# Norm shifts as two one-column steps, and new places for the FFN shift, the gate biases and ten other steps of an attention-and-FFN pipeline

## The edit

The shifts of the two norms, `omv[:, 7:9]`, were made by one instruction on two columns and are made by two on one column each. `gate_bias` goes from slot -4, position 11, to slot -2, position 14; `shift_halves` from the same place to slot 0, position 0. The load of `b1` gets a semaphore of its own, which `shift_bias` waits for, so that `shift_halves` and the first `hhi` wait for gamma and beta alone. The entries `r`, `b2`, `h_rstd`, `x_in`, `c_in`, `v_in` and `x_res` and, of the gates, `gmax`, `nm` and the first `fl` get other positions; `nm` stood one position ahead of the `gmax` that it waits for, and stands four behind it. The unread matmuls are 16 in place of 8 at the start, and one more every four positions up to the first unit, not up to slot -3 only: 31 more.

```diff
--- before.py
+++ after.py
@@ -27,19 +27,19 @@
 
     "T": (-4, 0), "h": (1, 3), "upd": (1, 6), "hT": (2, 6), "inter": (0, 9), "arg": (0, 11), "score": (0, 13),
 
-    "T_act": (-4, 0), "exp": (0, 11), "hn": (1, 13), "r": (1, 14), "hhi": (2, 6),
+    "T_act": (-4, 0), "exp": (0, 11), "hn": (1, 13), "r": (1, 15), "hhi": (2, 6),
 
     "hlo": (2, 7), "hint": (0, 9), "weigh": (0, 14), "hout": (1, 4), "state": (1, 6), "h_stats": (1, 5),
     "hs": (1, 7), "x1": (1, 8), "o_stats": (1, 9), "coef": (1, 12), "x_stats": (-5, 8), "q_norm": (-5, 12),
 
-    "norm": (1, 4), "b2": (1, 14), "h_rstd": (1, 6), "rstd": (1, 10), "kg": (1, 0), "decay": (0, 8), "mask": (0, 11),
-
-    "x_in": (-6, 15), "c_in": (-5, 6), "v_in": (0, 9), "x_res": (1, 2), "res": (1, 14),
+    "norm": (1, 4), "b2": (2, 0), "h_rstd": (1, 7), "rstd": (1, 10), "kg": (1, 0), "decay": (0, 8), "mask": (0, 11),
+
+    "x_in": (-6, 14), "c_in": (-5, 7), "v_in": (0, 10), "x_res": (1, 3), "res": (1, 14),
 }
 
 GATE = {
     "G1": (-1, 2), "G1_act": (-1, 2), "G2": (-1, 8), "G2_act": (-1, 9), "lf": (-1, 10), "cum": (-1, 11),
-    "gmax": (-1, 14), "nm": (-1, 13), "side_a": (-1, 14), "side_b": (0, 0), "side_c": (0, 2), "exps": (0, 3),
+    "gmax": (-1, 13), "nm": (0, 1), "side_a": (-1, 14), "side_b": (0, 0), "side_c": (0, 2), "exps": (0, 3),
     "fl": (0, 4), "rside": (0, 7), "ET": (0, 8), "fac": (0, 7),
 }
 
@@ -51,13 +51,16 @@
 }
 FIRST_GATE = {
     "G1": -13, "G1_act": -10, "G2": -10, "G2_act": -9, "lf": -5, "cum": -4, "gmax": -2, "nm": -4, "side_a": -1,
-    "side_b": -1, "side_c": 3, "exps": 2, "fl": 1, "rside": 6, "ET": 5, "fac": 3,
+    "side_b": -1, "side_c": 3, "exps": 2, "fl": 2, "rside": 6, "ET": 5, "fac": 3,
 }
 FIRSTS = 4
 
 
 W1_SLOT, W2_POS, SHIFT_POS = 1, 74, 3
-WARM = 8
+W2_STEP = 5
+WARM = 16
+
+BIAS_AT, HALVES_AT = (-2, 14), (0, 0)
 
 LAGP = 92
 LAG2 = 9
@@ -192,7 +195,7 @@
         ypsum = [pb("ypsum0"), pb("ypsum1")]
         zpsum = [pb(f"zpsum{m}") for m in range(SIDE)]
 
-        l_const, l_gw, l_bias, l_s1c = sem("l_const"), sem("l_gw"), sem("l_bias"), sem("l_s1c")
+        l_const, l_gw, l_bias, l_s1c, l_b1 = sem("l_const"), sem("l_gw"), sem("l_bias"), sem("l_s1c"), sem("l_b1")
         l_q1, l_w2 = [sem(f"l_q1_{k}") for k in range(KT)], [sem("l_w2_0"), sem("l_w2_1")]
         l_ex, l_ec = [sem(f"l_ex{k}") for k in range(EARLY)], [sem(f"l_ec{k}") for k in range(EARLY)]
         l_x, l_ctx, l_v, l_xr = sem("l_x"), sem("l_ctx"), sem("l_v"), sem("l_xr")
@@ -308,7 +311,7 @@
 
         def w2_due(s, pos, shift):
 
-            i, k = divmod(POS * s + pos - shift - W2_POS, 5)
+            i, k = divmod(POS * s + pos - shift - W2_POS, W2_STEP)
             return (i,) if k == 0 and 0 <= i < NJ else ()
 
         def shift_due(s, pos, after):
@@ -501,7 +504,7 @@
             act.dma_start(b2h[:, :], b2.rearrange("(o d) -> o d", o=1).broadcast_to([P, D])).then_inc(l_const, 16)
             act.dma_start(gcol[:, :], gamma.rearrange("(k p) -> p k", p=P), allow_slow_non_contiguous=True).then_inc(l_bias, 16)
             act.dma_start(bcol[:, :], beta.rearrange("(k p) -> p k", p=P), allow_slow_non_contiguous=True).then_inc(l_bias, 16)
-            act.dma_start(b1c[:, :], b1.rearrange("(k p) -> p k", p=P), allow_slow_non_contiguous=True).then_inc(l_bias, 16)
+            act.dma_start(b1c[:, :], b1.rearrange("(k p) -> p k", p=P), allow_slow_non_contiguous=True).then_inc(l_b1, 16)
             act.wait_ge(c_gwT, 1)
             act.activation(wg[:, 0:KT, 0:2 * NH], bankA[:, 0:KT * 2 * NH].rearrange("p (k h) -> p k h", h=2 * NH),
                            ACT.Copy, scale=8.0).then_inc(c_gcopy, 1)
@@ -558,7 +561,7 @@
                         k, hb = c % SIDE, c // SIDE
                         wait(act, s_["hT_psum"], c + 1)
                         if c == 0:
-                            act.wait_ge(l_bias, 48)
+                            act.wait_ge(l_bias, 32)
                         if k == 0:
                             wait(act, fc1_part, 4 * NJ * (hb - 1))
                         for kt in range(KT):
@@ -695,7 +698,7 @@
 
             def shift_halves():
 
-                dve.wait_ge(l_bias, 48)
+                dve.wait_ge(l_bias, 32)
                 dve.tensor_scalar(yhi[:, 0, :], w2h[:, NJ - 1, :].bitcast(F32), 0.0, None, ALU.mult)
                 dve.drain()
                 for k in range(KT):
@@ -714,6 +717,8 @@
                 turned = zpsum[q][:, :].rearrange("p (j k h r) -> p j k h r", j=KT, k=KT, h=2)
                 bt = vhalf[:, 0:KT * KT].rearrange("p (j k) -> p j k", k=KT)
                 dve.wait_ge(sh_turned, q + 1)
+                if q == 0:
+                    dve.wait_ge(l_b1, 16)
                 dve.tensor_reduce(bt, turned[:, :, :, :, 0], AX.X, ALU.add)
                 dve.drain()
                 dve.tensor_tensor(bt, bt, s1c[:, :].rearrange("p (k j) -> p j k", k=KT)[:, q * KT:(q + 1) * KT, :], ALU.mult)
@@ -844,7 +849,8 @@
                     if c >= 0:
                         wait(dve, s_["rstd"], c + LEAD + 1)
                         dve.tensor_scalar(omv[:, 6:7], rstd3[:, 1:2], 1.0, None, ALU.add)
-                        dve.tensor_scalar(omv[:, 7:9], rstd3[:, 1:3], omv[:, 0:1], -1.0, ALU.mult, ALU.mult
+                        dve.tensor_scalar(omv[:, 7:8], rstd3[:, 1:2], omv[:, 0:1], -1.0, ALU.mult, ALU.mult)
+                        dve.tensor_scalar(omv[:, 8:9], rstd3[:, 2:3], omv[:, 0:1], -1.0, ALU.mult, ALU.mult
                                           ).then_inc(s_["r_coef"], 1)
                     t = due("q_norm", s, pos)
                     if t > 0:
@@ -912,8 +918,9 @@
                         dve.tensor_copy(dec[:, :, :].rearrange("p b r -> p (b r)"), bankB[:, 3 * P:3 * P + SIDE * PR])
                         dve.drain().then_inc(s_["fac_ready"], 1)
 
-                    if pos == 11 and s == -4:
+                    if (s, pos) == BIAS_AT:
                         gate_bias()
+                    if (s, pos) == HALVES_AT:
                         shift_halves()
                     q = shift_due(s, pos, 7)
                     if q >= 0:
@@ -977,7 +984,7 @@
                     u = unit_at(s, pos)
                     if is_unit(u):
                         fc1(u, pos % 4)
-                    elif u < 0 and s < -2 and pos % 4 == 0:
+                    elif u < 0 and pos % 4 == 0:
                         warm(1)
                     q = shift_due(s, pos, 0)
                     if q >= 0:
```

## The program it belongs to

```python
x = x + mlstm(layernorm(x), ctx, ctx, igate_w, igate_b, fgate_w, fgate_b, ln_scale)
n = layernorm(x)                       # the block's own norm
h = layernorm(n) * gamma + beta        # the FFN's norm
y = silu(h @ dequant(fc1_q, fc1_scales) + fc1_bias)
x = n + 0.5 * (y @ dequant(fc2_q, fc2_scales) + fc2_bias)
```

## The kernel as it stood

| what | value |
|---|---|
| median of three runs | 1860.67 us (1855.6 to 1861.03) |
| profiled execution, its own time | 1859.04 us |
| span of the profile | 1857.3 us |
| TensorE matmul busy | 1747.9 us, 94% |
| VectorE busy | 1421.7 us, 77% |
| ScalarE busy | 1161.1 us, 63% |
| GpSimd busy | 1100.6 us, 59% |
| chain that ended last, by engine | PE 72%, DVE 12%, ACT 4%, issue 4%, DVEq 3%, POOL 3%, DMA 1% |
| lines of that chain with the smallest share that the page lists | 1% each; L847 is not among them |
| TensorE busy from 400 to 800 us | 391.49 of 400 us |

### Its profile

How to read it: one execution, slowest core, us unless ns; L and a number is a source line. 1 busy time by engine, 2 the same in 40 slices (tenths; PEclk the granted TensorE clock), 3 DMA queues, 4 the chain that set the end, 5 groups by cost and what they waited for, 6 DMA issues and landing times.

```text
span 1857.3 us, 30904 instructions
## 1 busy us (share of the span) xinstructions
PE 1747.9 (94%) x10685; PEld 1355.5 (73%) x10685; DVE 1421.7 (77%) x2865; ACT 1161.1 (63%) x2008; POOL 1100.6 (59%) x994
## 2 busy tenths in 40 slices
PE   4669899999999999999999999999999999999998
PEld 3546677777778777777777777777777777777776
DVE  3577987878877787887778788778878777777754
ACT  3456666666666666766666676666667566666554
POOL 1347776666656566555656666565665666656554
PEclk7668999999999999999999999999999999999999
DMA  4343331221212122121212213121221312111110
GB/s 134 118 121 103 97 109 45 70 80 46 86 58 86 46 80 74 45 93 58 80 52 80 69 43 100 48 84 58 70 79 41 103 46 70 62 57 58 40 46 23
DMA packets 100027, 132.70 MB, mean 71 GB/s; under 512 B 11440, under 2 KB 44272, under 8 KB 99872
## 3 DMA queue, kind: packets, MB, share of 16 engines
q1 hardware_dynamic: 96000, 130.06, 22.1%
q10 hardware_dynamic: 3872, 0.68, 0.2%
HBM read 97.14 MB, written 33.55 MB: 70 GB/s over the span
## 4 chain that ended last, share of the span: by engine, by line
PE 72%; DVE 12%; ACT 4%; issue 4%; DVEq 3%; POOL 3%; DMA 1%; ACTq 0%; POOLq 0%
PE zpsum L971 28%; PE ypsum L956 22%; PE bank L1126 6%; PE bank L1113 3%; PE bank L1101 2%; PE bank L1087 2%; PE bank L1028 2%; DVE ybuf L731 2%; POOL ybuf L440 1%; POOL ylo L423 1%; PE bank L1061 1%; DVEq L884 1%; DVE ybuf L742 1%; PE bank L1012 1%; PE bank L1006 1%
## 5 line engine op out<-in xcount | busy, mean ns | idle before, releaser
L423 POOL TENSOR_TENSOR ylo<-ybuf,yhi 128x512 fp32r<-128x512 f32 x256 | 329.8, 1288 | 424.8 <-ACT yhi L537 424.8
L956 PE MATMUL ypsum<-hhi,w 128*128 128x512 f32 x1024 | 448.9, 438 | 41.1 <-DVE vhalf L731 23.3
L971 PE MATMUL zpsum<-w2h,yhi 128*128 128x512 f32 x1024 | 402.7, 393 | 4.3 <-POOL ylo L423 4.1
L956 PE MATMUL ypsum<-hlo,w 128*128 128x512 f32 x1024 | 403.1, 394 | 0.0
L971 PE MATMUL zpsum<-w2l,yhi 128*128 128x512 f32 x1024 | 401.8, 392 | 0.0
L971 PE MATMUL zpsum<-w2h,ylo 128*128 128x512 f32 x1024 | 401.1, 392 | 0.0
L523 ACT ACTIVATE ybuf<-ypsum,b1c,s1c 128x512 f32<-128x512 f32 x256 | 198.3, 774 | 262.6 <-PE ypsum L956 163.9
L440 POOL TENSOR_TENSOR ybuf<-ybuf,vhalf 128x512 f32<-128x512 f32 x256 | 331.2, 1294 | 16.3 <-DVE vhalf L731 11.2
L956 PEld LDWEIGHTS ypsum<-hhi,w 128*128 128x128 f32 x1024 | 192.8, 188 | 145.3 <-issue 33.0
L731 DVE SCALAR_TENSOR_TENSOR ybuf<-ypsum,s1c,ybuf 128x512 f32<-128x512 f32 x256 | 190.9, 746 | 130.4 <-PE ypsum L956 76.1
L533 ACT ACTIVATE vhalf<-ypsum,s1c 128x512 f32<-128x512 f32 x256 | 174.6, 682 | 134.2 <-PE ypsum L956 133.2
(11 more groups left out here) (158 smaller groups left out, 2652.7 us busy)
## 6 DMA issues: line engine op xcount, KB each, us to landing
vaug<-in_ctx_dram SPq DMA_DIRECT2D x64, 256.0 KB, 3.6
xres<-in_x_dram SPq DMA_DIRECT2D x64, 256.0 KB, 2.6
resid_scratch<-xres SPq DMA_DIRECT2D x64, 256.0 KB, 2.0
rin<-resid_scratch SPq DMA_DIRECT2D x64, 256.0 KB, 4.5
out_dram<-rin SPq DMA_DIRECT2D x64, 256.0 KB, 2.1
xin<-in_x_dram SPq DMA_DIRECT2D x60, 256.0 KB, 2.7
cin<-in_ctx_dram SPq DMA_DIRECT2D x60, 256.0 KB, 2.7
early_x<-in_L_ffn_fc_q_dram SPq DMA_DIRECT2D x16, 256.0 KB, 4.0
```

Of the source, the lines that this page charges most:

```text
L423: pool.tensor_tensor(ylo[:, (u - 1) % YD, :], ybuf[:, (u - 1) % 2, :], yhi[:, (u - 1) % YD, :].bitcast(F32), ALU.subtract).then_inc(ylo_re ...
L956: last = pe.matmul(ypsum[k % 2][:, :], w1[:, k, j * P:(j + 1) * P], ht[:, n % 2, k, :], start=ht is hhi, stop=ht is hlo)
L971: last = pe.matmul(zpsum[m][:, :], yt, wt[:, j, :], start=j == 0 and wt is w2h and yt.tensor is yhi[:, 0, :].tensor, stop=j == NJ - 1 and ...
```

## Timing with the edit

The kernel now needs 0.8% less time.

The changed kernel takes 1844.11 us (1843.22 to 1844.27) against 1859.33 us for the kernel before beside it: a ratio of 0.992, 95% interval 0.9903 to 0.9937, or 15 us. The time lies in the range; most of the terms behind it do not hold.

What follows compares the result with a forecast made beforehand. TensorE was taken to nearly fill the time (391 of 400 us busy), with VectorE 12% of the chain that ended last. Terms of 13, 2, 3 and 3 us summed to 21 us: 1840 us, range 1816 to 1858.

Steps and rivals of the forecast that it cites:

- the split shift: VectorE, two one-column steps for the two-column shift in each of 64 chunks: 43 us less busy time, 13 us counted.
- the gate step `nm`: GpSimd's wait for `gmax`, 33.8 us in 11 groups: the later `nm` removes most of it, 2 us counted.
- the bias load: At the start, VectorE's 3.7 us wait for the bias load in `shift_halves` goes: 3 us counted.
- the clock: TensorE between 50 and 150 us, at granted clock 0.67 and 0.75: added matmuls may raise it, 3 us counted.
- the way to no change: What VectorE saves returns as waits for TensorE; within 0.3% given chance 0.15.
- The later `h_rstd` and `b2`: Risk: they hold up the next stages a fifth of a us in each of 64 chunks; part of the 1868 us slower case.
- The start: Start of the kernel: bias load wait gone, 3 us, and higher granted clock from added matmuls, 3 us.

## Review

### Why the prediction was right, and where its sum was not

The prediction gave 1840 us, 1816 to 1858, by a sum of 21 us: 13 for the split shift, 2 for the gate step `nm`, 3 for the bias load, 3 for the clock. The kernel took 1844.1 us, 15 us less than before. The direction and the size held; the main term did not. That the total came close is luck in good part: the largest term came to nothing in place, and most of what stood in its stead came from the later `b2` together with `gmax` and `nm`, of which the prediction had counted the one as a risk and the others at 2 us.

**The main cause of the 15 us is the order of the steps on VectorE and GpSimd, `gmax` and `nm` together with `b2`**, GpSimd's addition of the second FFN bias to the residual: these three entries alone gain about 10 us. All new places alone took 1849.0 us against 1860.2, a ratio of 0.9941 (0.9926 to 0.9956); `gmax`, `nm` and `b2` alone took 1851.7 against 1861.4, 0.9956 (0.9942 to 0.997). Neither part does it by itself: `gmax` and `nm` alone made the kernel slower, 1867.3 us against 1859.7, and the seven other places without them took 1861.5 us.

The reason is that four of VectorE's gate steps, on 128 columns between SBUF tensors, do not end before a GpSimd step that they meet while it runs: for the first of them 281 ns become 1,259 on average. In the kernel before, `nm` waited on GpSimd for `gmax` and was followed at once by `ylo` (the low half of a unit's activations) and `b2`, beside the two short gate steps of VectorE. With `gmax` ahead of the scores and `nm` later, GpSimd runs `ylo` earlier; if `b2` follows it, VectorE meets `b2` (1,259 ns); if `b2` stands behind the unit's sum, GpSimd is idle just then, the steps take 281 and 352 ns, and the second half of the unit's sum starts 1.0 us sooner. The Trainium skill says this in the page "SBUF — State Buffer", section "Who interferes with whom": a VectorE instruction in a mode that uses both ports, or with two SBUF inputs against a GpSimd step that reads SBUF, takes turns with GpSimd, and whichever issues second fully blocks. The trace agrees where the order is clear: in the kernel before, the second of the short gate steps started 0.19 us behind `ylo` and ended 0.13 us behind its end, 1.21 us long and not 0.35.

This tells why neither part works alone; most of the gain lies in other slots. The slot with the gate steps is 0.7 us longer with `gmax` and `nm` alone, 0.9 us longer with the seven other places alone, and with both only 0.12 us shorter than before, as the cast behind the short steps then meets the unit's sum (1,364 ns, before 465). In the fourth slot of each group of four, the later `b2` lets GpSimd reach a unit's sum 0.8 us earlier, and frees a VectorE step on eight columns that had met it, 0.49 us before and 0.16 after; that slot is 0.2 us shorter. With these three entries moved that makes 2.8 us over twelve groups in the trace, against 1.5 us over eleven for the slot with the gate steps. A further 4.2 us of the 14.8 us that the trace of the whole change gains lie in two slots, at about 160 and 1630 us, in which the granted clock of the kernel before fell to 0.50 (1.2 GHz) for some us while that of the changed kernel stayed full (2.4 GHz); with the three entries alone the same two slots gain 4.2 us too. The second of these falls is in none of the five traces with the later `b2` and in all five without; how the order of the steps leads to it is open, and so is the gain of about 2 us behind the last such slot.

**The split shift was counted at 13 us and is worth 2.5 us alone and nothing in place.** Alone it took 1857.7 us against 1860.2, 0.9987 (0.9976 to 0.9998). The changed kernel with the two-column shift put back took 1842.9 us, 0.9906 (0.9889 to 0.9923), against 0.992 (0.9903 to 0.9937) with the split. The saving itself was read nearly right: 972 ns became 408, where 304 were foretold. The step that failed is the share on the path. The shift was not listed on the chain that ended last, whose list ends at 1%, 19 us, and the prediction took that limit for its share; the chain holds 0.14 us of it. VectorE is freed early in a slot, and then waits for fc1's result: 88.3 us in 1,200 where it was 61.6. What the split does give, 0.27 us in the fourth slot of each group, goes with the same eight-column step, which then meets GpSimd's sum only at its end (0.16 us for 0.49). The later `b2` frees that step as well, so the two do not add. The prediction had named this, VectorE's saving returning as waits for TensorE, as the way to no change.

**The later `h_rstd` and `b2` were named as a risk, a fifth of a us more in each of 64 chunks.** The seven other places alone did cost time, 1861.5 us against 1859.7, but by 0.9 us in the slot with the gate steps alone; the fourth slot of a group got 0.2 us shorter, and the other two kept their lengths.

**`nm` was counted at 2 us as idle time of an idle engine.** What was missed is that GpSimd's idle time matters by when it falls, since VectorE is slowed by GpSimd's work and not by its waits: with its wait gone and `b2` left in place the kernel was 7.7 us slower.

**The start was counted at 6 us and measured 2.9 alone** (1857.3 us against 1860.2, 0.9982, 0.997 to 0.9994). The bias load was rightly on the path: it ended at 21.3 us in the chain, and with the start changed alone the first chunk is 3 us earlier. The granted clock between 50 and 100 us went from 0.67 to 0.75 of the full 2.4 GHz, a mean of stretches at either level, with the whole change and with the start alone; but the unread matmuls, 39 more in all, stand in the chain themselves, with 8.5 of its first 75 us, where they had 1.3. In the whole change 5.1 us are gained up to chunk 8, more than the start's own 1.9 us and the new places' 1.1 us there. Both parts alone lose time at chunk 5, 1.6 and 2.1 us, and the whole change loses 1.5 us there, so that they do not simply add. Load and matmuls were not separated, and why the start loses 1.6 us at chunk 5 is open.

Not tried alone: `b2`, `r`, `x_res` and the three loads. With `h_rstd` alone the kernel took 1857.4 us against 1861.4 (0.998, 0.9971 to 0.999). Its trace gains 1.7 us in the slots of chunks 29 to 32, the last ones of four sequences, which update no state; the rest, 2.7 us gained at chunk 7 and 1.6 us lost behind chunk 34, goes with falls of the granted clock that one of the two traces has and the other has not.

### What to carry to other kernels

Before pricing a shorter or moved step on one of two engines that take turns, lay their timelines side by side: the length of a step depends on what the other engine runs beside it, and removing a wait may only move a long step onto a short one. A line's share of the chain that ended last is not the price of shortening it: here 0.14 us of the chain stood against 19 us assumed and 2.5 us measured, since a shorter step also moves what runs beside it. What it gives is set by the wait that ends next behind it, and two parts of a change that remove the same wait do not add. Look at the granted clock before giving the gain of a slot to the order of its steps. Measure moves of several steps in pairs, not only one by one: here two that lose 8 us and 2 us win 11 us together.

### What the runs showed of the hardware

A shift on two columns took 220 ns in the slot with the gate steps, with GpSimd idle, and 1.20 us beside a GpSimd step, and one on one column 0.20 us beside the same step: the mean of the one-column steps is 204 to 205 ns wherever they stand, so that they do not wait for GpSimd's step to end. The next step, on 512 columns, does. VectorE and GpSimd around the shift, in the kernel before and then in the kernel after:

```profile
613.00 1.20 DVE L847 TENSOR_SCALAR omv<-rstd,omv 128x2 f32<-128x2 f32 x1
614.11 1.39 DVE L646 TENSOR_SCALAR xin<-xin,xmv,rstd 128x512 f32<-128x512 f32 x1
```

```profile
612.85 1.31 POOL L440 TENSOR_TENSOR ybuf<-ybuf,vhalf 128x512 f32<-128x512 f32 x1
```

```profile
606.31 0.20 DVE L852 TENSOR_SCALAR omv<-rstd,omv 128x1 f32<-128x1 f32 x1
606.43 0.20 DVE L853 TENSOR_SCALAR omv<-rstd,omv 128x1 f32<-128x1 f32 x1
606.55 1.20 DVE L649 TENSOR_SCALAR xin<-xin,xmv,rstd 128x512 f32<-128x512 f32 x1
```

```profile
606.15 1.32 POOL L443 TENSOR_TENSOR ybuf<-ybuf,vhalf 128x512 f32<-128x512 f32 x1
```

The wait goes the other way too: with `gmax`, `nm` and `b2` moved, GpSimd's step on `cin` (L456) started 0.04 us behind a VectorE step of 0.69 us between SBUF tensors (L742) and took 1.57 us; its mean is 1,455 ns there and 1,074 ns in the kernel before. The step of VectorE that reads a unit's sum from PSUM (L731, after L736) kept 744 to 748 ns on average in the kernels before and after, whatever GpSimd did.
